# Moving entries of a hand-laid schedule in a cross-attention and mixture-of-experts kernel

### Which function is being tuned?

```python
def attention(x, c, w_proj, b_proj):           # x is layer-normed; c is both keys and values
    q, k = heads(x) * scale, heads(c) * scale
    w = softmax(einsum('bthd,bshd->bhts', q, k), -1)
    return einsum('bhts,bshd->bthd', w, heads(c)).reshape(B, T, W) @ w_proj.T + b_proj

def ffn(x, Wg, W1, W2, W3):
    gate = einsum('bsd,ed->bse', x, Wg)
    gating = softmax(where(in_top_2(gate), gate, -inf), -1)
    hidden = silu(einsum('bsd,ehd->bseh', x, W1)) * einsum('bsd,ehd->bseh', x, W2)
    return einsum('bsed,bse->bsd', einsum('bseh,edh->bsed', hidden, W3), gating)

x = x + attention(layernorm(x), ctx, w_proj, b_proj)    # x (8, 512, 256)
x = x + ffn(layernorm(x), Wg, W1, W2, W3)
```

### What does the change do?

It changes constants alone: the offsets at which prologue, selection, DMA and weight work is due. No instruction is added, dropped or resized.

```diff
-AT_CHOOSE = 48
-AT_CLEAR = -12
+AT_CHOOSE = 45
+AT_CLEAR = -15
 AT_EXP = 8
 AT_K_HI = -18
-AT_K_IN = -25
-AT_K_LO = -8
-AT_K_PARTS = -15
+AT_K_IN = -32
+AT_K_LO = -7
+AT_K_PARTS = -16
 AT_MAX_ROW = -1
-AT_PICK = 49
+AT_PICK = 50
 AT_Q_HI = -13
 AT_Q_LO = -9
-AT_Q_PARTS = -9
+AT_Q_PARTS = -12
 AT_SCATTER = 53
-AT_V_IN = -12
+AT_V_IN = -7
 AT_WEIGH = 12
 AT_W_LO = (5, 9, 11)
-AT_W_OUT = (-5, 1, 10)
+AT_W_OUT = (-4, 0, 7)
 AT_X2_OUT = 38
 AT_X_IN = -33
-AT_X_NORM = (-15, -17, -15, -14)
-AT_X_RES = 17
-AT_X_ROOT = -16
+AT_X_NORM = (-14, -16, -15, -14)
+AT_X_RES = 19
+AT_X_ROOT = -11
 AT_Z_HI = 40
-AT_Z_LO = 43
+AT_Z_LO = 45
 AT_Z_NORM = (37, 37, 37, 38)
 AT_Z_ROOT = 38
-STEP_LN2 = (126, 139, 142, 145, 145)
-STEP_PREP = (-99, -95, -95, -91, -75)
-STEP_SLOT = 190
+STEP_LN2 = (126, 136, 142, 145, 145)
+STEP_PREP = (-99, -96, -95, -91, -74)
+STEP_SLOT = 191
```

More of the change, by code:

```diff
@@ L96 @@
 PER = H
-AT_CHOOSE = 48
-AT_CLEAR = -12
+AT_CHOOSE = 45
+AT_CLEAR = -15
 AT_EXP = 8
 AT_K_HI = -18
-AT_K_IN = -25
-AT_K_LO = -8
-AT_K_PARTS = -15
+AT_K_IN = -32
+AT_K_LO = -7
+AT_K_PARTS = -16
 AT_MAX_ROW = -1
-AT_PICK = 49
+AT_PICK = 50
 AT_Q_HI = -13
 AT_Q_LO = -9
-AT_Q_PARTS = -9
+AT_Q_PARTS = -12
 AT_SCATTER = 53
-AT_V_IN = -12
+AT_V_IN = -7
 AT_WEIGH = 12
 AT_W_LO = (5, 9, 11)
-AT_W_OUT = (-5, 1, 10)
+AT_W_OUT = (-4, 0, 7)
 AT_X2_OUT = 38
 AT_X_IN = -33
-AT_X_NORM = (-15, -17, -15, -14)
-AT_X_RES = 17
-AT_X_ROOT = -16
+AT_X_NORM = (-14, -16, -15, -14)
+AT_X_RES = 19
+AT_X_ROOT = -11
 AT_Z_HI = 40
-AT_Z_LO = 43
+AT_Z_LO = 45
 AT_Z_NORM = (37, 37, 37, 38)
 AT_Z_ROOT = 38
-STEP_LN2 = (126, 139, 142, 145, 145)
-STEP_PREP = (-99, -95, -95, -91, -75)
-STEP_SLOT = 190
+STEP_LN2 = (126, 136, 142, 145, 145)
+STEP_PREP = (-99, -96, -95, -91, -74)
+STEP_SLOT = 191
 STEP_TOP = 174
 STEP_TOP_INDEX = 177
-HALF_MISC = sorted([(-23, 'turn_q', 0), (-19, 'turn_q', 1), (10, 'max', 0), (16, 'max', 1), (24, 'max', 2), (33, 'max', 3), (37, 'heads', 0), (44, 'heads', 1), (49, 'heads', 2), (51, 'turn', 0), (57, 'heads', 3), (59, 'turn', 1), (61, 'project', 0), (63, 'project', 1), (67, 'project', 2), (71, 'project', 3), (79, 'turn_z', 0), (82, 'turn_z', 1), (85, 'logits', 0), (86, 'turn_l', 0), (94, 'prefix', 0)])
+HALF_MISC = sorted([(-23, 'turn_q', 0), (-19, 'turn_q', 1), (8, 'max', 0), (20, 'max', 1), (24, 'max', 2), (35, 'max', 3), (37, 'heads', 0), (43, 'heads', 1), (49, 'heads', 2), (51, 'turn', 0), (57, 'heads', 3), (59, 'turn', 1), (61, 'project', 0), (63, 'project', 1), (65, 'project', 2), (71, 'project', 3), (78, 'turn_z', 0), (79, 'turn_z', 1), (85, 'logits', 0), (86, 'turn_l', 0), (94, 'prefix', 0)])
 FIRST, LAST = -27, PER * (B - 1) + 51
```

### What did one profiled run look like?

How to read it: one execution, slowest core, us unless ns; L and a number is a source line. 1 busy time by engine, 2 the same in 40 slices (tenths; PEclk the granted TensorE clock), 3 DMA queues, 4 the chain that set the end, 5 groups by cost and what they waited for, 6 DMA issues and landing times.

```text
span 873.2 us, 19848 instructions
## 1 busy us (share of the span) xinstructions
PE 786.5 (90%) x6376; PEld 474.0 (54%) x6376; DVE 599.6 (69%) x1224; ACT 547.7 (63%) x970; POOL 440.8 (50%) x431
## 2 busy tenths in 40 slices
PE   0588899999999899898989999999999999999995
PEld 0112233323333232232337888888888888888884
DVE  4888889988899899799915567555555555555553
ACT  3268779788898878977784544444444444444442
POOL 4554456687777967766544675323222222222222
PEclk9999989999999999998999999999999999999998
DMA  8692664948577493763275879999996789483832
GB/s 176 220 266 91 192 185 79 287 144 234 149 221 225 135 254 131 211 186 136 91 252 177 236 233 265 311 285 294 245 253 152 174 242 253 58 251 51 251 51 25
DMA packets 106722, 167.50 MB, mean 192 GB/s; under 512 B 55584, under 2 KB 84000, under 8 KB 102048
## 3 DMA queue, kind: packets, MB, share of 16 engines
q1 hardware_dynamic: 93216, 148.77, 59.2%
q0 software_dynamic: 13440, 17.90, 10.5%
HBM read 119.75 MB, written 42.55 MB: 186 GB/s over the span
## 4 chain that ended last, share of the span: by engine, by line
PE 44%; POOL 3%; issue 2%; ACT 2%; DVE 1%; DMA 1%; SPq 0%; POOLq 0%; ACTq 0%; DVEq 0%
PE ps L1375 9%; PE ps L1379 9%; PE ps L1377 9%; PE ps L1397 4%; PE ps L1393 4%; PE ps L1395 4%; PE ps L1299 2%; DMA w<-w_parts 1%; PE ps L1284 1%; POOL out L770 1%; POOL slots L472 1%; ACT probs L843 1%; PE ps L1402 1%; DVE neg_max L974 1%; PE ps L1271 0%
## 5 line engine op out<-in xcount | busy, mean ns | idle before, releaser
L974 DVE TENSOR_REDUCE neg_max<-ps 128x2 f16<-128x1024 f32 x256 | 307.0, 1224 | 37.3 <-PE ps L1271 34.4
L843 ACT ACTIVATE probs<-ps 128x1024 f32<-128x1024 f32 x256 | 259.4, 1026 | 59.8 <-PE ps L1284 57.7
L770 POOL DMA_INDIRECT out<-y,aim x72 | 114.1, 1584 | 240.0 <-DMA out<-y,aim 148.3
L1375 PE MATMUL ps<-zt,w 128*128 128x256 f16 x792 | 216.0, 273 | 3.3 <-issue 2.4
L1379 PE MATMUL ps<-zt,w 128*128 128x256 f16 x792 | 215.9, 273 | 0.0
L1377 PE MATMUL ps<-zt,w 128*128 128x256 f16 x792 | 215.9, 273 | 0.0
L877 ACT ACTIVATE silu<-ps 128x256 f32<-128x256 f32 x216 | 82.7, 383 | 186.0 <-PE ps L1379 179.1
L1175 DVE SCALAR_TENSOR_TENSOR hid<-ps,silu 128x256 f32<-128x256 f32 x216 | 91.8, 425 | 145.4 <-ACT silu L877 136.0
L1299 PE MATMUL ps<-probs,v_ext 128*32 128x512 f32 x1024 | 140.8, 622 | 3.3 <-ACT heads L911 2.5
L1271 PE MATMUL ps<-k_stack,q_stack 48*128 48x512 f16 x512 | 106.3, 414 | 36.2 <-ACT probs L843 19.3
L1284 PE MATMUL ps<-q_stack,k_stack 49*128 49x512 f16 x512 | 103.8, 404 | 13.1 <-DVE neg_max L974 6.9
(11 more groups left out here) (126 smaller groups left out, 889.5 us busy)
## 6 DMA issues: line engine op xcount, KB each, us to landing
w<-w_parts SPq DMA_DIRECT2D x36, 1408.0 KB
w<-w_parts SPq DMA_DIRECT2D x36, 768.0 KB
w_in<-in_w SPq DMA_DIRECT2D x16, 704.0 KB, 5.9
v_ext<-in_v SPq DMA_DIRECT2D x8, 1024.0 KB, 6.0
k_stack<-k SPq DMA_DIRECT2D x48, 128.0 KB, 4.3
q_stack<-qt SPq DMA_DIRECT2D x48, 128.0 KB, 8.5
w_in<-in_w SPq DMA_DIRECT2D x8, 768.0 KB, 5.6
w_parts<-w_hi SPq DMA_DIRECT2D x16, 352.0 KB, 2.3
```

The source lines that it names most:

```text
L770: nc.gpsimd.indirect_dma_start(out=out, out_offset=bass.IndirectOffsetOnAxis(ap=aim[frm][:, t, 0:1].bitcast(U32), axis=0), in_=y[frm][:, t ...
L843: nc.scalar.activation(probs[g % 2][:, j:j + 2, k, :], pair_banks[PLACE["exp", u] % 3], ACT.Exp, scale=0.25).then_inc(s_exp, 1)
L974: nc.vector.tensor_reduce(neg_max[b % 2][:, g, c:c + 3:2, i], pair_banks[PLACE["max", u] % 3], AX.X, ALU.max, negate=True).then_inc(s_red, 1)
L1375: nc.tensor.matmul(dst, w[:, kk, 1, cols], z16[:, kk, :], start=(kk == 0), stop=False)
```

### How fast was the old version?

| | |
|---|---|
| median of 3 runs | 874.8 us (874.38 to 875.0) |
| profiled execution | 875.0 us |
| its span | 873.2 us |
| TensorE busy | 786.5 us (90%) |
| VectorE busy | 599.6 us (69%) |
| ScalarE busy | 547.7 us (63%) |
| GpSimd busy | 440.8 us (50%) |

### What happened to the run time?

The kernel now needs 1.0% more time.

The changed kernel takes 881.0 us (median; 878.28 to 884.15 over 7 runs). The kernel before, run again beside it, has a median of 871.81 us over all 7 of its runs. The ratio is 1.0101 with a 95% interval of 1.007 to 1.0132: slower by 1%, some 9 us. The profiled executions have spans of 878.7 us after and 873.2 us before. The same kernel before ranged from 865.69 to 878.4 us over all comparisons of this study, so what a kernel is worth is told here by its ratio to the kernel before, timed beside it, and the single profiles only show the mechanism.

What follows compares the result with a forecast made beforehand. The prediction held that only waits can move, with TensorE binding in attention, closely followed by the other engines. It summed 874.8 - 3 (earlier copy of the row of maxima) + 1 (later root) = 872.8 us, range 867 to 880 us.

Steps and rivals of the forecast that it cites:

- faster was its likeliest side: Whole kernel: faster by over 0.2% at chance 0.54, within 0.2% at 0.18, slower by over 0.2% at 0.28.
- the copy of the row of maxima issues about 2 us sooner: SyncE in attention: the third row's copy goes out sooner behind less traffic, saving three quarters of 4.1 us, about 3 us.
- the low half of z and the choice move behind the third weight split and the root behind the slot pick: GpSimd in attention: later work and a later root for the next batch lose 1 us over all batches.
- The strongest way to the other side: Attention: late root and selection make ScalarE and TensorE wait 1 us or so in 7 batches, about 880 us; slower 0.28.
- no constant changes TensorE's waits of 15.2 us for exponentials and 5.2 us for maxima: Attention loop, 90 to 430 us: these TensorE waits belong to the loop itself and stay as they are.
- whatever attention gains or loses reaches the end one for one: From 480 us on: expert tiles start when attention ends and keep TensorE full, so any change carries through whole.

### Why was the prediction wrong?

It said 872.8 us in a range of 867 to 880 us, and faster was its likeliest side; the kernel takes 881.0 us, 1% slower than before.

**The main cause.** On GpSimd the change puts the low half of z (3.2 us of work) behind the third weight split of each batch. GpSimd then idles through that split's load, does the split, then the low half of z, then the choice of experts (the selection, `sel`), and the choice is ready only after TensorE wants it for the prefix matmul, the first to use it. With the low half of z alone put back ahead of that split, the changed kernel takes 870.63 us, ratio to before 0.997, against 1.0101: in the company of the other moves that one position is worth 1.3%, more than the whole loss. How long the choice was ready before the prefix matmul started, in us, in the first five batches of each trace (a minus: how long TensorE waited for it; 0.14 or 0.15 us lie between the two also where it waits, so 0.15 means that it came just in time):

| kernel | batch by batch | ratio to before |
|---|---|---|
| before | 0.77, 0.78, 0.79, 0.77, 2.90 | 1 |
| SyncE's new order alone | 0.78, 0.78, 0.78, 0.78, 2.69 | 0.9947 |
| GpSimd's new order alone | 0.15, 0.47, 0.14, -0.25, -0.43 | 1.0009 |
| both new orders | 0.14, -1.46, 0.52, -0.32, -0.68 | 1.0037 |
| changed | -0.74, -0.42, -0.50, -1.52, -1.36 | 1.0101 |
| changed, low half of z put back | 2.63, 3.00, 2.62, 2.92, 2.29 | 0.997 |
| changed, all of GpSimd's order put back | -0.44, -0.50, -0.44, -0.44, 1.98 | 1.0043 |
| changed, turn_z transposes put back | 0.15, 0.37, -0.44, -0.26, -0.49 | 1.0051 |

The choice did not come 3.2 us later, as the change also took the next batch's root from ahead of it, 1.9 us of work behind a wait for VectorE (0.32 to 0.97 us in the first four batches of the trace before). In the second batch it was ready at 221.18 us, against 221.10 before, but TensorE wanted it at 220.91 instead of 221.88. The kernel with the low half back has both out of the way: ready at 214.72 us, matmul at 217.72.

**It is a clash, not a cost by itself.** GpSimd's new order alone in the kernel before gave 1.0009 (0.9983 to 1.0034), although GpSimd waited 81.3 us for weight loads there as well. With SyncE's new order as well it gave 1.0037, where the single effects multiply to 0.9956; with the side jobs as well (the moves of TensorE's side jobs and those on ScalarE and VectorE) 1.0101. The side jobs are nearly as large a part: SyncE's order with them, GpSimd's being the old one, gave 1.0043, where SyncE's alone gave 0.9947. In that kernel the root for the next batch stands ahead of the choice and waits for VectorE (1.76 us in the second batch), and the choice is late again. That fits the same cause, but the root's place was not tried by itself. Within the side jobs the turn_z transposes count: with these alone put back in the changed kernel the ratio is 1.0051, and the waits for the selection are 1.6 us instead of 4.5 us. Why two transposes that lie some 7 slots ahead of the prefix shift this race is not shown.

**Step by step.**

- That the copy of the row of maxima issues about 2 us sooner, a gain of about 3 us in all: right in the main. It issued 0.8 us after its row was ready instead of 2.2 us, the waits fell from 4.1 to 1.5 us in the trace, and SyncE's new order alone gave 0.9947, about 0.0053 x 872 = 4.6 us, somewhat more than forecast.
- That the low half of z and the choice move behind the third weight split and the root behind the slot pick, at 1 us lost over all batches: this is the step that failed. With a gain of 4.6 us beside it and a kernel some 9 us slower, what stands in the place of that 1 us is, by estimate, about 14 us (9.2 + 4.6). It priced moves on an engine that is busy half of the time (50%) as free. It looked at the slack of one consumer, ScalarE's wish for the next batch's root, and not at that of the choice. The root did have room (ready at 218.95 us, taken up by ScalarE at 224.06), but the choice ended at 221.10 us for a prefix matmul at 221.88. It did not see that the low half of z had been filling a load wait, so that behind the load its 3.2 us come on top. The measured price of that one move, in the changed kernel, is 1.3%, 11 us.
- The moves of TensorE's side jobs, and of ScalarE's and VectorE's steps, are not in the sum: they were put at nothing without a reason. With both new orders but none of these moves the kernel had a ratio of 1.0037, with them 1.0101: 0.6%, some 5.6 us.
- The strongest way to the other side, in which root and selection come late and ScalarE and TensorE wait 1 us or so in each of 7 batches, about 880 us: its mechanism is near to what happened, and its size is in part luck. Its sum gives 880.8 us, just outside the stated range. TensorE waited for the selection in 5 batches and not 7, 4.5 us in all, and ScalarE waited for the second norm's root and not for the next batch's.
- That no constant changes TensorE's waits of 15.2 us for exponentials and 5.2 us for maxima: wrong. From 90 to 430 us the first rose to 19.1 us and the second fell to 2.0 us. In the kernel after, ScalarE waits for the second norm's root, which GpSimd gives late, and TensorE behind it. Timeline of the kernel after:

```profile
296.18 0.20 POOL L690 TENSOR_TENSOR shift<-shift,con 128x4 f32<-128x4 f32 x1
...
296.42 1.58 ACT L848 ACTIVATE z_n<-x,shift,rstd 128x256 f32<-128x256 f32 x3 [2.32 <-POOL shift L690]
...
298.96 0.39 PE L1271 MATMUL ps<-k_stack,q_stack 48*128 48x512 f16 x2 [2.97 <-ACT probs L843]
```

  It is a smaller share than it looks. The kernel with the low half of z back still has four such waits of 2.23 to 2.53 us and loses nothing. Over all its waits together, 60 to 520 us, TensorE waited 36.8 us in the profile of before, 37.8 us in the changed kernel and 33.4 us in it with the low half of z back.
- That whatever attention gains or loses reaches the end one for one: right within the traces, 4.7 us at the last heads copy and 5.5 us at the end.
- The lower clock was not in the sum. Windows of the kernel after, on either side of the end of the longest wait for the selection (1.52 us, ended at 329.09); behind the times of the engines stand the granted clock, the DMA share and GB/s:

```profile
325.00:330.00 5.00, 3.48 (x33) 1.34 (x33) 3.14 (x5) 2.79 (x4) 4.34 (x11) 1.00 1.02 363
330.00:335.00 5.00, 5.00 (x25) 1.70 (x24) 3.69 (x9) 2.78 (x4) 3.86 (x11) 0.66 0.23 95
```

  and its timeline there:

```profile
329.09 0.18 PE L1351 MATMUL ps<-sel,upper 128*128 128x32 f16 x1 [1.52 <-POOL sel L717]
...
329.67 0.38 PE L1271 MATMUL ps<-k_stack,q_stack 48*128 48x512 f16 x2
...
332.16 0.64 PE L1271 MATMUL ps<-k_stack,q_stack 48*128 48x512 f16 x2
```

  After the wait the same pair of matmuls takes 0.64 instead of 0.38 us, and the granted clock of the stretch is 0.66. This is one case: at the other four waits for the selection the windows of 5 us around them are at full clock, and other low stretches follow waits for exponentials (0.54 in 190 to 195 us, where one of 3.25 us ended). The kernel with the low half of z back, whose prefix matmul was at 322.95 us, has no such wait and no such drop here:

```profile
325.00:330.00 5.00, 5.00 (x38) 1.41 (x37) 4.96 (x11) 3.80 (x5) 3.41 (x8) 1.00 0.25 100
330.00:335.00 5.00, 4.57 (x37) 1.40 (x33) 4.71 (x8) 4.67 (x8) 3.78 (x5) 1.00 0.31 108
```

  Summing 5 us x (1 - granted clock) over the windows of 60 to 520 us gives 8.6 us for the profile of before, 15.3 us for the changed kernel and 10.2 us for it with the low half of z back. From before to changed this sum rises by 6.7 us and all of TensorE's waits by only 1.0 us, with spans 5.5 us apart: the waits for the selection took the place of others, and the lower clock was granted longer. Between the last two kernels the spans differ by 9.0 us, all waits by 4.4 us and this sum by 5.1 us. That these add up roughly is no proof: each is of one profile, and at the lower clock TensorE isn't always what binds. The Trainium skill ("TensorE: Matmul & The Clock Gate", Part 1) says that the clock has two levels, chosen by how busy the engine has been lately. The Trainium skill ("Perfetto Trace Analysis", Matmul Optimizations) also says "it's important that matmuls execute back-to-back in batches". The drop to 0.66 behind the 1.52 us wait agrees with both; the full clock behind the wait of 1.36 us that ended at 382.53 shows that not every such gap lowers it.

**What stays open.** How the loss divides between the waits and the lower clock; why the side jobs, the turn_z transposes above all, matter as much as they do (the side jobs alone in the kernel before were not run); and the remaining moves (the maxima transposes, the statistics steps of VectorE, ScalarE's normalisation order) were not run one by one.

### What carries over to other kernels?

An engine that is busy half of the time can still set the pace: ask of each moved job when its consumer needs its result, and how much is to spare now (here 0.8 us for the choice of experts, which a different mix of jobs ahead of it and a TensorE that came 1 us sooner used up). Before moving a job off a place where the engine waits for a load, see whether the job was filling that wait; ahead of the load it was free here, behind it its 3.2 us came on top. And judge a bundle of schedule moves in parts: this one held a gain of 0.5% (SyncE's order) and a loss of 1.3% (one position on GpSimd, in company of the rest), and the parts did not add up.

### What was not expected of the hardware?

- A wait of TensorE was followed by the lower clock in some places and not in others, and not by its length: in the changed kernel one of 1.52 us that ended at 329 us was followed by a granted clock of 0.66 over 5 us, while one of 2.97 us that ended at 246 us was followed by 1.00 up to 255 us.
- The kernel before varied from 865.69 to 878.4 us from one execution to the next, with a mean granted clock of 0.981 in one of 874.03 us and of 0.993 in one of 867.52 us. Differences under half a per cent in such a kernel need many runs: with 10 runs of the tried kernel against 13 to 24 of the one before the intervals here are still 0.4 to 0.7% wide.
- A TensorE wait made 0.5 us longer by moving a transpose out of it (1.62 to 2.12 us) changed no time that could be measured: 0.9964 (0.9942 to 0.9986) against 0.9947 (0.9926 to 0.9968).
